# Recurrent loop with one level, weights fetched ahead of the branches, and the residual sum written beside the state

### What does this kernel compute?

```
x = x + attention(norm(x))                 # L0_conv, 1x1 projections
x = x + recurrent(norm(x))                 # L0_ffn: the part that is changed
x = x + deformable_conv(relu(norm(x)))     # L1_conv, then a batch norm
x = x + mixture_of_experts(norm(x))        # L1_ffn, top 8 of 16
```

```python
def step(h, p):
    op = jnp.argmax(h[0, 0, :NOPS])
    ...                                            # y = attention of h with the weights of op
    h = jnp.where(p['am'][op], y, h)
    z = jax.nn.relu(h @ p['w1'][op] + p['b1'][op]) @ p['w2'][op] + p['b2'][op]
    h = jnp.where(p['fm'][op], z, h)
```

### What does the change do?

The nest becomes one loop of 17 rounds, left through its stride: behind both steps the stride is set to 1, or to 18 when `code` has the bit of `NONE`, which is 256 now. There is no `live` any more, and what `finish` did on TensorE and VectorE is moved behind the loop. On SyncE `fetch` itself issues the three DMAs, ahead of every branch, for a step that does not come too (the row is then clamped, and SyncE waits for the landing). TensorE's wait for `clear_pe` moves behind the fillers of the step.

VectorE writes `xs`, x plus the step's output, in two halves straight from PSUM, ahead of `u`; `u` itself then raises `clear_pe`. Ahead of the loop POOL writes `xs` once, for the case that no step runs. The norm behind the loop reads `xs`, and so does the residual sum of the convolution.

The fillers change: 15 warm and 2 long ones ahead of the loop, 1 long behind a step, two L486 ahead of the second step, 2 long behind the norm. In the experts' part two short ones (`keep_short`, 128 columns) and a second `keep_clock` are added. The first `clear_pe` and `clear_act` are raised behind VectorE's unpacking.

```diff
-NEST = (3, 3, 2)
-NONE = 4 * STEPS
+ROUNDS = (STEPS + 1) // 2
+NONE = 256
-FILL = (0, 1)
-LONG = 3
+LONG = 1
+FILL = (0, 2)
...
+        def keep_short(n, bank):
+            for _ in range(n):
+                nc.tensor.matmul(ps[:, bank, 0:P], meanm, cst[:, 0:P], start=True, stop=True)
...
                 if body.loads:
                     eng.reg_mul(wi, cur, OPS)
                     eng.reg_add(wi, wi, op)
+                    eng.reg_alu(wi, wi, STEPS * OPS - 1, ALU.min)
+                    body.load(eng, wi, p)
+                    with eng.If_cmp(code, NONE, "IS_GE"):
+                        body.finish(eng, p)
                 eng.reg_add(cur, cur, 1)
...
-            with eng.Fori(0, NEST[0]), eng.If_cmp(live, 1, "IS_EQ"), \
-                    eng.Fori(0, NEST[1]), eng.If_cmp(live, 1, "IS_EQ"), eng.Fori(0, NEST[2]):
+            with eng.Fori(0, ROUNDS, stride):
                 for p in range(2):
-                    with eng.If_cmp(live, 1, "IS_EQ"):
-                        with eng.If_cmp(code, NONE, "IS_LT"):
...
-                        with eng.If_cmp(code, NONE, "IS_GE"):
-                            body.finish(eng)
-                            eng.reg_mov(live, 0)
+                    with eng.If_cmp(code, NONE, "IS_LT"):
...
+                eng.reg_alu(stride, code, 8, ALU.logical_shift_right)
+                eng.reg_mul(stride, stride, ROUNDS)
+                eng.reg_add(stride, stride, 1)
...
         class PEBody:
...
+            def cleared(self, pe):
                 pe.wait_ge(sem("c_wa"), 2 * BP)
                 pe.wait_ge(sem("c_wd"), 1)
                 pe.wait_ge(sem("clear_pe"), 1)
-                pe.sem_clear(sem("clear_pe"))
...
-            def ffn(self, pe, wi, p, fetch):
+            def ffn(self, pe, p, fetch):
                 keep_clock(FILL[p], 7)
                 w2 = w2b1[:, p, 0:C]
+                self.cleared(pe)
+                pe.sem_clear(sem("clear_pe"))
                 pe.wait_ge(sem("l_w1_%d" % p), 16)
...
                 keep_long(LONG, 7)
-                fetch()
+                fetch(1 - p)
...
-            def finish(self, pe):
-                norm_pe(pe, 3, lambda j: (sem("b_x"), j + 1), 0)
-                keep_long(LONG + 1, 5)
...
         class DVEBody:
...
+            def begin(self, dve, p):
+                dve.wait_ge(sem("l_xs"), J)
+                dve.sem_clear(sem("l_xs"))
...
-                nc.vector.tensor_scalar(u[:, :], ps[:, 4, :], b2[:, p:p + 1], None, ALU.add).then_inc(sem("l_h"), 1)
-                dve.wait_ge(sem("l_h"), 1)
-                self.end(dve, p)
+                for j in range(J):
+                    half = slice(j * N, j * N + N)
+                    nc.vector.scalar_tensor_tensor(out=xs[:, half], in0=ps[:, 4, half], scalar=b2[:, p:p + 1],
+                                                   in1=x[:, half], op0=ALU.add, op1=ALU.add).then_inc(sem("l_xs"), 1)
+                self.clear(dve, p)
+                nc.vector.tensor_scalar(u[:, :], ps[:, 4, :], b2[:, p:p + 1], None, ALU.add).then_inc(sem("clear_pe"), 1)
...
             pool.wait_ge(sem("b_u"), 3)
+            summed(nc.gpsimd)
             nc.gpsimd.memset(xwin[:, :, 0:XTOP, :], 0.0).then_inc(sem("zero_x"), 1)
...
-            keep_warm(18, 7)
-            keep_long(LONG, 7)
+            keep_warm(15, 7)
+            keep_long(2, 7)
             recurrent(pe, PEBody())
+            norm_pe(pe, 3, lambda j: (sem("l_xs"), j + 1), 0, src=xs)
+            keep_long(2, 5)
...
+                keep_short(1, 1)
                 pe.wait_ge(sem("e_in"), 2)
...
+                keep_short(1, 1)
                 pe.wait_ge(sem("e_hid"), 1)
...
-                keep_clock(1, 1)
+                keep_clock(2, 1)
...
-            dve.sem_inc(sem("clear_pe"), 1)
-            dve.sem_inc(sem("clear_act"), 1)
             dve.wait_ge(sem("zero_c"), 3)
...
             dve.wait_ge(sem("table"), 16)
+            dve.sem_inc(sem("clear_pe"), 1)
+            dve.sem_inc(sem("clear_act"), 1)
             recurrent(dve, DVEBody())
+            dve.wait_ge(sem("zero_x"), 5)
...
-                nc.vector.scalar_tensor_tensor(out=x[:, half], in0=ps[:, 7, half], scalar=bn[:, 4:5], in1=x[:, half],
+                nc.vector.scalar_tensor_tensor(out=x[:, half], in0=ps[:, 7, half], scalar=bn[:, 4:5], in1=xs[:, half],
```

More of the change, by code:

```diff
@@ L233, in metaformer_kernel @@
         assert len(loop_sems) == len(LOOP) + len(ATT)
-        for n in ("l_pick", "go_pe", "go_act", "go_sp", "clear_pe", "clear_act"):
+        for n in ("l_pick", "l_xs", "go_pe", "go_act", "go_sp", "clear_pe", "clear_act"):
             sem(n)
@@ L539, in recurrent, with fetch @@
             wi = eng.alloc_register("wi")
-            live = eng.alloc_register("live")
+            stride = eng.alloc_register("stride")
             has_att = eng.alloc_register("has_att")
             has_ffn = eng.alloc_register("has_ffn")
-            def fetch():
+            def fetch(p):
                 body.start(eng)
@@ L602, in ffn, with finish, begin, attention @@
                     sem("l_b2_%d" % p), 16)
-                fetch()
+            def finish(self, sp, p):
+                for name in ("w1", "w2", "b2"):
+                    sp.wait_ge(sem("l_%s_%d" % (name, p)), 16)
+            def begin(self, sp, p):
+                pass
+            def attention(self, sp, wi, p):
+                i = sp.snap(wi, min_val=0, max_val=STEPS * OPS - 1)
+                w4 = dr("L0_ffn_w4")[bass.ds(i, 1), :, :].rearrange("o c d -> (o c) d")
+                sp.dma_start(rs4[:, :, :].rearrange("p a c -> p (a c)"), every_pair(w4)).then_inc(
+                    sem("l_attn_w_%d" % p), 16)
+            def ffn(self, sp, p, fetch):
+                fetch(1 - p)
             def no_ffn(self, sp, p, fetch):
-                fetch()
-            def finish(self, sp):
-                pass
+                fetch(1 - p)
         class PEBody:
@@ L616, in start, with begin @@
                 pe.sem_clear(sem("go_pe"))
-            def begin(self, pe):
+            def begin(self, pe, p):
+                pass
+            def cleared(self, pe):
                 pe.wait_ge(sem("c_wa"), 2 * BP)
@@ L673, in attention, with ffn @@
                 att_act(act, "r_", 0.0)
-            def ffn(self, act, wi, p, fetch):
+            def ffn(self, act, p, fetch):
                 act.wait_ge(sem("l_w2_%d" % p), 16)
@@ L683, in ffn @@
                 act.sem_inc(sem("l_done"), 1)
-                fetch()
+                fetch(1 - p)
             def no_ffn(self, act, p, fetch):
                 act.sem_inc(sem("l_done"), 1)
-                fetch()
-            def finish(self, act):
-                pass
+                fetch(1 - p)
         class DVEBody:
@@ L712, in attention, with ffn @@
                 dve.wait_ge(sem("r_fin"), 1)
-            def ffn(self, dve, wi, p, fetch):
+            def ffn(self, dve, p, fetch):
                 dve.wait_ge(sem("l_w2_%d" % p), 16)
@@ L740, in pick, with summed @@
                 dve.sem_clear(sem("l_pick"))
[L742 to L759 removed]
+        def summed(eng):
+            for j in range(J):
+                half = slice(j * N, j * N + N)
+                eng.tensor_tensor(xs[:, half], x[:, half], u[:, half], ALU.add).then_inc(sem("l_xs"), 1)
         def pick_op(dve, name):
@@ L1428, in _ @@
             dve.wait_ge(sem("table"), 16)
+            dve.sem_inc(sem("clear_pe"), 1)
+            dve.sem_inc(sem("clear_act"), 1)
             recurrent(dve, DVEBody())
+            dve.wait_ge(sem("zero_x"), 5)
+            for j in range(J):
+                centered, scale = norm_dve(dve, 3, j)
+                nc.vector.scalar_tensor_tensor(out=xwin[:, j, XTOP:XTOP + H, :],
+                                               in0=centered.rearrange("p (r c) -> p r c", r=H), scalar=0.0,
+                                               in1=scale.rearrange("p (r c) -> p r c", r=H),
+                                               op0=ALU.max, op1=ALU.mult).then_inc(sem("c_u"), 1)
             link(nc.vector.tensor_tensor(offb[:, :].rearrange("p (t k g) -> p t k g", t=3, g=DG),
```

80 lines of the change are left out of this document (33 added, 47 removed).

### What did one profiled run look like?

The page is one execution under the profiler, slowest core; times in us unless marked ns, Lnnn a source line. Parts: engine busy times, 40 slices in busy tenths (PEclk is TensorE's granted clock), DMA queues, the critical chain, the costliest instruction groups (busy, mean ns, idle before and its releaser), DMA issues.

```text
span 133.0 us, 3161 instructions
## 1 busy us (share of the span) xinstructions
PE 119.0 (89%) x1212; PEld 84.0 (63%) x1213; DVE 72.5 (54%) x147; ACT 68.3 (51%) x121; POOL 24.6 (18%) x32
## 2 busy tenths in 40 slices
PE   6969889998989899999795899999999987989891
PEld 5546566668323325488784778988888976656650
DVE  0189985428452342204999969789595004346142
ACT  3453795278230402402997996987956651347000
POOL 8994000007600000000434205014000000000000
PEclk9999999999999999999999999999999999999958
DMA  3544000000101000000000000000000000000002
GB/s 114 150 72 97 0 0 5 0 0 10 30 0 25 8 7 2 0 0 5 0 0 5 0 0 5 0 5 0 0 7 0 5 0 2 0 5 0 0 5 84
DMA packets 2653, 2.16 MB, mean 16 GB/s; under 512 B 1290, under 2 KB 2346, under 8 KB 2632
## 3 DMA queue, kind: packets, MB, share of 16 engines
q0 software_dynamic: 464, 0.67, 2.6%
q1 hardware_dynamic: 1736, 0.65, 1.9%
q10 hardware_dynamic: 432, 0.55, 1.2%
HBM read 1.60 MB, written 0.26 MB: 14 GB/s over the span
## 4 chain that ended last, share of the span: by engine, by line
PE 58%; DVE 21%; ACT 9%; issue 6%; DMA 2%; SPq 2%; DVEq 0%; ACTq 0%
PE ps L493 9%; PE ps L962 9%; DVE smat L898 5%; PE ps L976 4%; PE ps L986 4%; PE ps L486 3%; PE ps L1275 3%; PE ps L286 3%; ACT tx L833 2%; DMA bvrow<-in_L_conv_bv 2%; DVE smatT L719 2%; PE ps L510 2%; PE ps L506 2%; PE ps L636 2%; PE ps L498 2%
## 5 line engine op out<-in xcount | busy, mean ns | idle before, releaser
L898 DVE TENSOR_TENSOR smat<-ty,tx 128x1536 f32<-128x1536 f32 (+1 forms) x14 | 21.5, 1555 | 4.3 <-ACT tx L833 4.3
L939 ACT ACTIVATE smatT<-ps 128x1536 f32<-128x1536 f32 x12 | 17.4, 1452 | 7.8 <-PE ps L962 7.7
L962 PE MATMUL ps<-cst,smat 128*128 128x128 f32 x144 | 18.1, 275 | 2.6 <-DVE smat L898 2.3
L962 PEld LDWEIGHTS ps<-cst,smat 128*128 128x128 f32 x144 | 15.7, 140 | 4.3 <-DVE smat L898 3.2
L486 PE MATMUL ps<-cst 128*128 128x256 f32 x44 | 12.6, 399 | 0.0
L493 PE MATMUL ps<-cst 128*128 128x512 f32 x26 | 12.1, 604 | 0.0
L986 PE MATMUL ps<-samp,wc 128*128 128x128 f32 x72 | 11.0, 291 | 0.0
L976 PE MATMUL ps<-smatT,xt 128*32 128x96 f32 x384 | 10.4, 249 | 0.3 <-ACT samp L930 0.3
L986 PEld LDWEIGHTS ps<-samp,wc 128*128 128x128 f32 x72 | 8.9, 190 | 1.6
L815 POOL TENSOR_SCALAR disty<-disty 128x288 f32<-128x288 f32 x3 | 6.3, 2088 | 17.2 <-ACT disty L822 17.2
L976 PEld LDWEIGHTS ps<-smatT,xt 128*32 128x32 f32 x384 | 7.9, 109 | 2.3 <-issue 1.8
(11 more groups left out here) (195 smaller groups left out, 193.0 us busy)
## 6 DMA issues: line engine op xcount, KB each, us to landing
cst<-in_cst ACTq DMA_DIRECT2D x1, 278.0 KB, 3.8
x<-in_x SPq DMA_DIRECT2D x2, 128.0 KB, 3.2
ew<-in_L_ffn_weight POOLq DMA_DIRECT2D x4, 64.0 KB, 2.3
ew<-in_L_ffn_weight POOLq DMA_DIRECT2D x1, 256.0 KB, 4.3
cst<-in_cst ACTq DMA_DIRECT2D x1, 129.0 KB, 3.2
w<-in_L_ffn_ffn_w SPq DMA_DIRECT2D x2, 64.0 KB
out<-fin SPq DMA_DIRECT2D x1, 128.0 KB, 1.7
out<-fin ACTq DMA_DIRECT2D x1, 128.0 KB, 1.8
```

What stands on the lines that cost most here:

```text
L898: return nc.vector.tensor_tensor(smat[:, n % 3, BP * part.start:BP * part.stop, :].rearrange("p u (g r c) -> p (u g) r c", g=DG, c=W), ty[ ...
L939: nc.scalar.activation(smatT[:, n % 2, :, :, :].rearrange("p k g n -> p (k g n)"), ps[:, bank:bank + 3, :].rearrange("p b n -> p (b n)"), ...
L962: last = nc.tensor.transpose(ps[:, bank + u // BP, (u % BP) * P:(u % BP + 1) * P], smat[:, n % 3, u, :], ident)
```

### How fast was the old version?

| what | us |
|---|---|
| median of 3 runs | 134.95 (134.52 to 134.99) |
| the profiled execution | 134.91 |
| its span, first to last instruction | 133.0 |
| its mean granted TensorE clock | 0.987 of full speed |
| TensorE busy | 119.0 (89% of the span) |
| VectorE busy | 72.5 (54%) |
| ScalarE busy | 68.3 (51%) |
| POOL busy | 24.6 (18%) |

### What was predicted before the run?

It saw TensorE's chain of waits, covered by fillers, with weight DMAs, sequencer branches and the tail's half clock behind them. Gains 1.1 + 0.9 + 1.7 + 1.85 + 0.85 = 6.4 took 134.91 to 128.5 us; range 127.6 to 130.2.

### What happened to the run time?

Faster: a run takes 3.5% less time than it did.

The changed kernel takes 130.06 us (median of 4 runs, 129.70 to 130.28) against 134.94 of the kernel before: ratio 0.9647, interval 0.9630 to 0.9663. The profiled execution took 130.04 us, span 128.2. The forecast was 128.5: sign and range hold, but the gains add up to 4.87 us, not 6.4. The time lies 0.14 inside the stated range (127.6 to 130.2) and outside the forecast's own (127.7 to 129.3). (Ratios compare undisturbed executions; where a kernel's own times form two groups, both are given.)

A forecast was written before the change was run, and what follows sets the result against it.

The forecast's parts named there:

- first step: Start to TensorE's first step of the recurrent loop: fewer fillers and earlier weights start it 1.1 us sooner, between 0.1 and 1.2.
- second step: From the first to the second loop step: earlier weight issue and fewer long fillers start it 0.9 us sooner, between 0.2 and 1.05.
- rival 2: Ahead of the first step: the go comes only when VectorE's copy is done, start at 36.1, total 130.1 us; chance 0.04.
- Exit: Second step's start to the norm's first Square: 6.45 us instead of 8.15, gain 1.7, between 1.2 and 2.0.
- norm to convolution: Norm behind the loop to the offset convolution: starts at 55.25 instead of 57.10, gain 1.85; 1.5 if exit branches came back.
- Tail: Last matmuls and stores: added fillers hold the clock at 1.00, so the last pairs run faster, gain 0.85 us.
- The first: Rival: the clock still falls in the tail or at another thin place, 0.85 + 0.9, total 130.25 us; chance 0.11.
- the port rule: VectorE and GpSimd share a port one holds for a whole instruction; VectorE's copy would end 1.25 us later, at 36.1.
- The third: Rival: second step does not follow the earlier DMA (branches and fillers, or longer transfer); pitch near 8, 129.4 us; chance 0.06.

### Why was the prediction right, and where it was not?

The forecast named five gains, and the stretches show all five. Four stretches fell short of it, by 1.61 us in all: first step 0.53, convolution 0.52, the stores' end 0.39, second step 0.17; the others gave 0.08 back. That the time still lies in the stated range is in part luck, since its upper end was drawn to take in rivals that did not occur; the price of rival 2, 130.1, is almost the measured time, though its mechanism is absent.

*First step, 0.57 for 1.1.* The fillers end at 34.50 and the weights are there at 34.39, as worked out (34.5, 34.4). The step that failed is the choice between its two ends: I named the sequencer as what is late next, and then took a value near the fillers' end because "the sequencer's start shifts with them". The start did shift; one branch then took 1.10 us instead of the 0.36 of before. Without the skipped code it takes 0.24. TensorE now comes to the branch 1.5 earlier and, by the timing above, has to wait for its code; in this execution the 16 KB transfer ahead of it took long, 1.42 us. In the second execution of the same kernel it took 0.93 and the branch 0.51. There the step starts 3.82 after VectorE's last operation on `u` (L1434, 31.25), against 4.42 here (30.67) and 4.96 before (30.70): the whole 1.1 is gained, and only the work ahead of the loop took 0.6 longer. So most of the 0.53 missing belongs to this one execution.

*Second step, 0.73 for 0.9.* The weights landed 6.88 after the first step's start instead of 7.84, 0.96 earlier (1.05 forecast), but the two fillers that I had put beneath the transfer hold the step until 0.41 after that. Which of the two comes last was left to bounds, and I took a value between them; the fillers, which start behind the branch L577, set the pitch at 7.29 instead of 7.12.

*Exit, 1.69 for 1.7, and norm to convolution, 1.77 for 1.85.* Both hold, in the parts too: x plus output's first half ends at 47.87, the sequencer's last branch at 48.05, and L512's first weight load begins at 48.10, 0.05 behind that. But I priced the second mostly as fillers, with "the branches came back" as a remainder. The old loop with new fillers shows that the branches alone cost as much.

*Convolution, -0.52, not in the sum.* I took everything behind the norm as moved without change. Its matmuls are the same 144, but the instruction stream reaches them sooner after the loop, and its next piece comes late. This is shown by code that never runs: 16 or 4 skipped matmuls make it 3.98 or 3.99.

*Tail, 0.95 for 0.85, then 0.39 back.* The clock stayed and the mechanism is right. The sum ended at the last issue and took the rest as fixed; two stores that come closer have packets that overlap and take longer. Why they do is not shown. And the term was read from an execution whose clock fell. Of the 50 runs of the kernel before that were made beside the experiments, 26 have a mean granted clock of 0.979 to 0.987, like the profiled one, and 24 have 0.998 or more; their medians are 135.18 and 134.76 us. No trace tells where the clock fell in those 26. If it was in the tail, the fillers save some 0.4 us, and only in a run whose clock would have fallen.

*The rivals.* The first did not occur (clock 1.00 through TensorE's last work). The second did not: VectorE's sequencer raised the go at 31.26, while VectorE still ran the copies ahead of L1441, which itself began at 31.68. That copy now took 5.01 us, to 36.69, right after POOL's last memset (36.61); the prediction, which counted on L1166's memset alone, had 36.1. The trace agrees in this with the port rule of the Trainium skill that the prediction names (SBUF — State Buffer, section SBUF: two separate sides). The copy held nothing: in the kernel without attention code VectorE's next instruction starts 0.76 before the copy's record ends and takes its usual time:

```profile
32.22 5.01 DVE L1440 COPY ebcol<-cst 16x128 f32<-16x128 f32 x1
...
36.47 0.76 DVE L737 TENSOR_SCALAR smatT<-ps,w2b 128x512 f32<-128x512 f32 x1
```

The third had its mechanism right (fillers in the DMA's place) at a fifth of its price: the pitch is 7.29, not 8.

*Open:* why the transfer ahead of the first step's skip varies from 0.93 to 1.42 us, what TensorE does in the 1.4 to 1.5 us between its end and the end of the skip, and where exactly a piece of the instruction stream begins. The trace has the transfers' times, not their addresses.

### What carries over to other kernels?

Before cutting a filler, ask what runs on the same engine's sequencer beneath it: a filler that ends last may hide branches that would end at the same time, and then only both together pay. Count the code that an engine skips or runs through after a jump as a cost of its own, and look for idle time that the profile puts down to "issue" with a 16 KB instruction transfer in it or close ahead of it. When the end of a kernel gets tighter, follow it to the last packet, not to the last issue.

### What did the runs show of the hardware that was not expected?

- A branch on TensorE over code that never runs took from 0.21 us (the attention matmuls gone) to 3.48 us (16 matmuls more than the kernel has); 4 matmuls more cost nothing. In the first step it ended 1.40 to 1.54 us behind a 16 KB instruction transfer in ten executions.
- TensorE's code arrives in 16 KB transfers; a late one left 0.37 to 0.68 us from one weight load to the next in a convolution that otherwise has one every 28 ns (4 us for 144).
- The way out of three nested loops cost TensorE's sequencer 4.2 us: 14 branches, 11 of them 0.20 to 0.21 us each, and the register instructions between them.
- Two stores of 128 KB issued 0.43 us apart took 0.95 and 0.84 us for their packets (0.63 and 0.53 to 1.20 and 1.09 over eleven executions), 0.86 apart 0.53 and 0.52.
- The record of a copy on VectorE that writes 16 x 128 numbers stayed open for 5.01 us, until GpSimd's work had ended, while the next VectorE instruction already ran.
